# Reordering the opening of a cross attention and the last pass of a feed forward in a one-core decoder layer

### What is the reference?

```python
x = x + linear_attention(layernorm(x), Wq, Wk, Wv, Wo, bo)
# cross attention, for every batch b of 16
q = rope(layernorm(x) @ Wq); k, v = split(ctx @ Wkv); k = rope(k)
x = x + softmax(q @ k.T / 4) @ v @ Wout + bout
# feed forward
y = (silu(x_n @ Wg.T) * (x_n @ Wu.T)) @ Wd.T      # x_n = layernorm(x)
x = x + y / sqrt(mean(y * y) + 1e-6)
```

### What was edited?

Seven edits. (1) The variances of the cross attention's layer norm are worked out for batches 0 to 3, then 4 to 11, then 12 to 15, instead of 0 to 11 and 12 to 15; the first part stands earlier in VectorE's order, the second behind the norm of batch 1, with its power on GpSimd between the rotations of k 0 and k 1. (2) `normalise` waits for the part that holds its batch. (3) ScalarE copies the high slots of q 0 ahead of the first columns of k 0. (4) TensorE makes the first logits of batch 1 ahead of the turn of batch 0's maxima. (5) The high slots of k 2 go from VectorE to ScalarE. (6) So do those of q 2. (7) In the feed forward's last pass the squares of the rows are made in steps 2 to 4 instead of 2 to 5, and the means and sums stand one step sooner.

```diff
@@ linear_attention, vector
         divide(TOTAL - 2, 0)
+        attention.variances(dve, 0)
         low_o(TOTAL - 3, 1)
         attention.ctx_low(dve, 0, 0)
         add_y(TOTAL - 4, NB - 4)
-        attention.variances(dve, 0)
...
         attention.normalise(dve, 1)
+        attention.variances(dve, 1)
@@ CrossAttention.normalise
-        early = isinstance(m, int) and m < 5
-        dve.wait_ge(self.rstd_done, 1 if early else 2)
+        part = sum(m >= first for first in self.BATCHES[:2]) if isinstance(m, int) and m < 5 else 3
+        dve.wait_ge(self.rstd_done, part)
@@ vector_step
-            self.variances(dve, 1)
+            self.variances(dve, 2)
@@ gpsimd
             self.rotate(pool, "k", 0)
+            invert(1)
             self.rotate(pool, "k", 1)
...
-            invert(1)
+            invert(2)
@@ tensor_head
+        self.logits(pe, 1, 1, 0)
         self.turn_max(pe, 0, True)
-        self.logits(pe, 1, 1, 0)
@@ scalar_head
+        self.slots_high(act, "q", 0, 0)
         for j in range(2):
             self.copy_k_cols(act, 0, 0, j)
-        self.slots_high(act, "q", 0, 0)
...
         self.copy_max(act, 0)
+        self.slots_high(act, "k", 2, 0)
...
         self.exponential(act, 0, 0)
+        self.slots_high(act, "q", 2, 0)
@@ vector_head
-        self.fill_slots(dve, "k", 2, 0)
+        self.fill_slots(dve, "k", 2, 0, "scalar")
...
-        self.fill_slots(dve, "q", 2, 0)
+        self.fill_slots(dve, "q", 2, 0, "scalar")
@@ 
-    BATCHES, MEASURED = (0, 12, 16), 36
+    BATCHES, MEASURED = (0, 4, 12, 16), 36
@@ FeedForward.scalar_step
-        if tb >= 1 and 2 <= c < 6:
-            self.square(act, 4 * (tb - 1) + c - 2)
+        for t in self.squared_in(tb, c):
+            self.square(act, 4 * (tb - 1) + t)
...
+    NORMED = 7
+
+    def squared_in(self, tb, c):
+
+        if tb == 0:
+            return ()
+        if tb + 1 < self.PASSES:
+            return (c - 2,) if 2 <= c < 6 else ()
+        return {2: (0, 1), 3: (2,), 4: (3,)}.get(c, ())
@@ FeedForward.vector_step
-        if tb >= 1 and c == 6:
+        first = self.NORMED if tb + 1 < self.PASSES else self.NORMED - 1
+        if tb >= 1 and c == first - 1:
             self.mean_squares(dve, self.PARTS[tb - 1])
-        if tb >= 1 and 7 <= c < 11:
-            self.add_normed(dve, 4 * (tb - 1) + c - 7)
+        if tb >= 1 and first <= c < first + 4:
+            self.add_normed(dve, 4 * (tb - 1) + c - first)
@@ FeedForward.pool_step
-        if tb >= 1 and c == 6:
+        if tb >= 1 and c == (self.NORMED if tb + 1 < self.PASSES else self.NORMED - 1) - 1:
             self.invert_rms(pool, tb - 1)
```

### What does the profiler show before the change?

How to read it: one execution, slowest core, us unless ns; L and a number is a source line. 1 busy time by engine, 2 the same in 40 slices (tenths; PEclk the granted TensorE clock), 3 DMA queues, 4 the chain that set the end, 5 groups by cost and what they waited for, 6 DMA issues and landing times.

```text
span 1523.0 us, 25710 instructions
## 1 busy us (share of the span) xinstructions
PE 1497.8 (98%) x9310; PEld 1241.2 (81%) x9310; DVE 846.7 (56%) x1803; ACT 575.6 (38%) x1103; POOL 490.1 (32%) x330
## 2 busy tenths in 40 slices
PE   6999999999999999999999999999999999999998
PEld 5888888888888888888888877888888777887886
DVE  5633333334443333533334577777776898676767
ACT  4331212122121112212111256666666776544453
POOL 2441303104004004013031166444445446464533
PEclk9999999999999999999999999999999999999999
DMA  5110100100001001001000100000000000000001
GB/s 173 56 56 1 56 1 1 56 0 23 34 2 56 0 1 56 0 2 63 1 1 1 39 12 7 10 9 9 8 5 10 15 13 1 1 11 18 28 1 56
DMA packets 35326, 33.99 MB, mean 22 GB/s; under 512 B 12163, under 2 KB 27538, under 8 KB 35222
## 3 DMA queue, kind: packets, MB, share of 16 engines
q1 hardware_dynamic: 35222, 32.60, 6.6%
HBM read 27.87 MB, written 4.19 MB: 21 GB/s over the span
## 4 chain that ended last, share of the span: by engine, by line
PE 97%; DVE 1%; DMA 1%; issue 1%; ACT 1%; POOL 0%; SPq 0%; ACTq 0%; DVEq 0%
PE c_ps_g L2265 11%; PE a_kv_ps L50 8%; PE c_ps_y L2281 8%; PE a_kv_ps L52 8%; PE a_kv_ps L51 8%; PE b_ps_x L822 6%; PE a_q_ps L50 4%; PE a_q_ps L52 4%; PE a_q_ps L51 4%; PE a_last_ps L50 4%; PE a_last_ps L52 4%; PE a_last_ps L51 4%; PE a_kvm_ps L408 4%; PE a_num_ps L417 4%; PE b_ps_s L879 3%; PE b_ps_t L918 2%
## 5 line engine op out<-in xcount | busy, mean ns | idle before, releaser
L540 DVE COPY a_kv_diag<-a_kvm_ps 64x130 f32<-64x130 f32 x256 | 74.3, 290 | 451.9 <-PE a_kvm_ps L408 450.1
L2364 DVE SCALAR_TENSOR_TENSOR c_acc<-c_ps_g,c_gu_s,c_acc 128x512 f32<-128x512 f32 x264 | 191.1, 749 | 63.5 <-ACT c_acc L2334 34.2
L314 ACT ACTIVATE a_k_rows<-a_kv_ps 128x256 f32<-128x256 f32 x128 | 49.1, 384 | 398.4 <-PE a_kv_ps L52 398.4
L277 POOL TENSOR_TENSOR a_odd<-raw,ones 128x1024 fp32r<-128x1024 f32 (+1 forms) x12 | 29.2, 2464 | 270.4 <-PE a_last_ps L52 270.4
L563 DVE TENSOR_TENSOR x<-x,a_last_ps 128x512 f32<-128x512 f32 x128 | 88.0, 687 | 32.4 <-PE a_last_ps L52 32.0
L329 ACT ACTIVATE a_q_cols<-a_q_ps 128x512 f32<-128x512 f32 x64 | 38.1, 597 | 177.6 <-PE a_q_ps L52 177.6
L50 PE MATMUL a_kv_ps<-even,a_h_colsh 128*128 128x512 f32 x256 | 102.9, 402 | 0.0
L52 PE MATMUL a_kv_ps<-even,a_h_colsl 128*128 128x512 f32 x256 | 101.2, 395 | 0.0
L51 PE MATMUL a_kv_ps<-even,a_h_colsh 128*128 128x512 f32 x256 | 100.8, 394 | 0.0
L50 PE MATMUL a_kv_ps<-a_odd,a_h_colsh 128*128 128x512 f32 x256 | 100.1, 391 | 0.0
L52 PE MATMUL a_kv_ps<-a_odd,a_h_colsl 128*128 128x512 f32 x256 | 99.8, 390 | 0.0
(11 more groups left out here) (404 smaller groups left out, 3946.4 us busy)
## 6 DMA issues: line engine op xcount, KB each, us to landing
raw<-in_L_attn_Wk SPq DMA_DIRECT2D x8, 512.0 KB, 5.1
raw<-in_L_attn_Wv SPq DMA_DIRECT2D x8, 512.0 KB, 6.3
raw<-in_L_attn_Wq SPq DMA_DIRECT2D x8, 512.0 KB, 3.7
raw<-in_L_attn_Wo SPq DMA_DIRECT2D x8, 512.0 KB, 7.1
x<-in_x SPq DMA_DIRECT2D x3, 1024.0 KB, 11.2
out_x<-x SPq DMA_DIRECT2D x3, 1024.0 KB, 4.3
normed<-in_ctx SPq DMA_DIRECT2D x16, 128.0 KB, 2.0
raw<-in_L_xattn_Wq SPq DMA_DIRECT2D x1, 1024.0 KB, 5.3
```

Source lines behind the costliest of these rows:

```text
L540: ins = dve.tensor_copy(kv_diag[p][at, :, AUG * e:AUG * (e + 1)], kvm_ps[at, 0:PAIRS * 2 * AUG].rearrange("p (j e) -> p j e", j=PAIRS) [:, ...
L2364: dve.scalar_tensor_tensor(acc, self.psum("group", n, q), self.gu_s[:, a, n % self.C, k:k + 1], acc, ALU.mult, ALU.add).then_inc(self.summ ...
```

### How long did it take before?

| what | value |
|---|---|
| median of 3 runs | 1525.67 us (1524.93 to 1525.72) |
| the profiled execution, its own time | 1526.38 us |
| span of that execution in the profile | 1523.0 us |
| PE busy | 1497.8 us (98%) |
| VectorE (DVE) busy | 846.7 us (56%) |
| ScalarE (ACT) busy | 575.6 us (38%) |
| GpSimd (POOL) busy | 490.1 us (32%) |
| share of PE in the chain that ended last | 97% |
| mean granted TensorE clock | 0.999 |

### What was predicted before the run?

The prediction took TensorE as the limit, 98% busy, with only its idle and slow stretches to win. Its terms, 0.5 + 0.6 + 0.2 + 2.8 = 4.1 us, gave 1521.6 us, range 1519.9 to 1524.2.

### Did it help?

The edit hardly moved the run time (-0.33%).

The changed kernel takes 1520.78 us (median of 7 runs, 1519.95 to 1521.94), the kernel before 1525.62 us in the runs taken beside it: 4.8 us less, a ratio of 0.9967 with a 95% interval of 0.9957 to 0.9978. The profiled execution took 1521.77 us, its span 1518.8 us (before: 1526.38 and 1523.0).

What follows compares the result with a forecast made beforehand.

Steps and rivals of the forecast that it cites:

- That TensorE is the limit and only its idle and slow stretches can be won: Where the change acts: TensorE 98% busy over the span; three winnable stretches opening the cross attention, none ending the feed forward.
- The norm of batch 0: Cross attention opening: TensorE's 0.85 us wait shrinks with a power on 4 columns, not 12; 0.5 us won net.
- the 0.5 us that the prediction gave back: Cross attention opening: variances now stand ahead of work TensorE also needs, costing about 0.5 us.
- The slots of q 0: Cross attention opening: TensorE's 0.56 us wait goes when ScalarE makes the high part before two column copies; 0.6 us won.
- The logits ahead of the maxima: Cross attention opening: batch 1's logits ahead of the turn of the maxima take away some 0.2 us more.
- The slots of k 2: Cross attention opening: copy on ScalarE closes 1.50 us idle, clock holding returns 1.5 us; 2.8 us after a 0.2 gap.
- the gap of 0.2 us that was taken off for the exponential: Cross attention opening: a gap of about 0.2 us opens before the exponential, taken off 3.0 us.
- The feed forward's earlier sums: Feed forward's end: TensorE runs without a gap into its last products, so sums one step earlier are worth 0.
- The strongest way to the other side: Cross attention opening: ScalarE delivers columns and exponential late, gap moves, clock falls again, 1527 us; chance of slower 0.05.
- The sum of 4.1 us: Whole kernel: 0.5 + 0.6 + 0.2 + 2.8 us won, giving 1521.6 us.

### Why was the prediction right, and where it was not?

The main cause of the 4.8 us is one place in the opening of the cross attention. There VectorE copied the slots of k 2 between two row maxima, 1.59 us long because it came 0.25 us behind a multiply of GpSimd's; TensorE stood idle for 1.50 us, and its clock was granted at 0.50 for about 3.4 us behind that. The change closes the idle time and keeps the clock at 1.00: 1.36 and 1.47 us in the trace, 2.8 of the 3.9 us that the traces of the two kernels differ by, counted from one matmul just ahead of the change. All that is called won below is counted so. With the new order of the logits and ScalarE's copy of k 2 both undone the kernel took 1524.67 us against 1520.78 us, with 1.51 us idle and the clock at 0.50 again.

- That TensorE is the limit and only its idle and slow stretches can be won: right. Its busy time, which holds the slow stretch too, went from 1497.8 to 1496.8 us, the span from 1523.0 to 1518.8 us.
- The norm of batch 0, priced at 0.5 us: 0.53 us. The power on GpSimd went from 2.27 to 1.01 us, and the matmul behind the moved variances starts 0.48 us later than it did, for the 0.5 us that the prediction gave back; TensorE's wait there grew from 0.35 to 0.51 us.
- The slots of q 0, priced at 0.6 us: 0.3 us, since what is won stood at 0.53 us before them and at 0.81 us at the first logits of batch 0. This term was mis-sized. The wait of 0.56 us is gone, but TensorE's turns of k just ahead of these slots took 0.99 us where they had taken 0.79 us, and 0.11 us of what was won is lost again between the turn of the slots and the first logits.
- The logits ahead of the maxima, priced at 0.2 us: 0.3 us, from 0.81 us to 1.12 us at the second logits of batch 1; with the order alone changed in the kernel before it was 0.33 us there. But this edit does more than its price says, see the next point.
- The slots of k 2, priced at 2.8 us: 2.8 us. The size was right, and so was the chain of idle time and clock; the gap of 0.2 us that was taken off for the exponential came to 0.05 us at the transposed logits ahead of it, and the idle time closed by 1.36 and not 1.5 us. The reason was too narrow: all of it was put down to the copy's place on ScalarE. With this copy alone back on VectorE the kernel took 1521.57 us and lost 0.42 us in the trace, since the new order lets VectorE's copy start 0.16 us ahead of GpSimd's multiply, when it takes 0.76 us. With only the two copies moved in the kernel before, 2.77 us were won in the trace. Either edit closes most of the idle time or all of it, and with both undone all of it is back. That the prediction did not see this overlap cost it nothing here, since both edits were in the change; that is luck and not reasoning.
- The slots of q 2 had no price. With their copy alone back on VectorE the kernel took 1522.48 us: 1.31 us more in the trace, spent in the step behind, where TensorE waited 0.75 and 0.65 us for VectorE. The same two waits, 0.76 and 0.65 us, stood in the kernel before with the order alone changed and both copies left on VectorE, which won nothing that could be measured (1524.49 us). In the kernel before itself they did not stand, so this edit keeps a new wait from opening and adds nothing to the sum. This step was missing; the sum came out only because the change had the edit in it.
- The feed forward's earlier sums, priced at 0: with its part undone the kernel took 1520.70 us against 1520.78 us. TensorE had no idle time from 1440 to 1512 us in either kernel.
- The strongest way to the other side, that ScalarE with 2 us more of copies would be late: it was not. TensorE did not wait before the third logits of batch 1, was busy all through 905 to 908 us behind them, and its clock stayed at 1.00.

The sum of 4.1 us is close to the 3.9 us of the traces, with one term 0.3 us too large and another 0.1 us too small. The medians differ by 4.8 us, with an interval of 3.4 to 6.6 us. The profiled spans differ by 4.2 us, and 0.4 us of that lies ahead of the matmul from which the traces are counted, where no edit acts. The rest of the difference between trace and medians is not explained; it lies within the interval.

On the contest of VectorE and GpSimd, the traces show the same copy of the slots of k 2 in four kernels. It takes 1.59 and 1.58 us when it starts 0.25 and 0.24 us behind GpSimd's multiply, and ends 0.56 and 0.55 us after the multiply's end. It takes 0.76 us twice when it starts 0.16 and 0.17 us ahead, with the multiply at 1.73 us instead of 1.28. The Trainium skill, in "SBUF — State Buffer", section "Who interferes with whom", states that such instructions of the two engines take a shared pair of ports as an exclusive lock, and that the one that issues first holds it for its whole length. By that rule it is the order of the starts that decides who pays, and these rows agree.

The clock was granted at 0.50 behind the 1.50 us of idle time in the kernel before. It fell likewise behind the 1.51 us with both edits undone, and stayed at 1.00 behind gaps of 0.53 and 0.54 us in two others. These are single profiles, and the fall seems not to come in every execution of the kernel before: in 10 of its 47 runs beside the experiments the mean granted clock was 1.000, while 3.4 us at 0.50 would take 0.001 off it. Those ten took 1522.49 to 1524.04 us, against a median of 1525.18 us for all 47. The Trainium skill, in "TensorE: Matmul & The Clock Gate", section "What's actually happening", has two clocks only, 1.2 and 2.4 GHz; the rows at 0.50 and 1.00 agree. Windows with a value between, as 0.98 and 0.95 around the stretch in the kernel before, hold a part of each: cut into windows of 1 us, three in a row show 0.50.

### What carries over to other kernels?

Price an idle stretch of TensorE with what its clock loses behind it: here 1.36 us of idle time brought 1.47 us more. Look at what runs beside a slow copy before it is moved, since a start 0.4 us sooner may make it fast where it is. And judge a combination by undoing its parts together as well as singly: the loss from one part undone (0.42 us) said little of what the pair was worth (3.12 us).

### What did the runs show that was not expected?

- The same 128 x 1024 copy on VectorE takes 0.76 or 1.59 us, by whether it starts 0.16 us ahead of GpSimd's multiply or 0.25 us behind it.
- The clock can fall without a long gap ahead of it. With the order alone changed, TensorE waited 0.38 us for a load of the scales at 1178 us, and the clock went to 0.68 and 0.50 in the windows from 1180 to 1184 us. The kernel with both edits undone had a like wait of 0.43 us and a like fall (0.51 and 0.63 from 1182 to 1186 us). In the other six profiles there is neither the wait nor the fall. That the wait causes it was not tested.
- The kernels with the long idle stretch have times that spread more: 1522.49 to 1530.02 us in 47 runs of the kernel before and 1523.75 to 1527.77 us in ten with both edits undone, against 1519.95 to 1521.94 us in seven of the changed kernel. The spread goes with the granted clock: the 8 runs of before at a mean of 0.995 took 1527.53 us or more, the 10 at 1.000 took 1524.04 us or less. Where the longest runs lose their clock was not profiled.
